# GpSimd takes the subtraction for the low part of the layer input, and all engines call their work in another order

**Profiler page.** The page is one execution under the profiler, slowest core; times in us unless marked ns, Lnnn a source line. Parts: engine busy times, 40 slices in busy tenths (PEclk is TensorE's granted clock), DMA queues, the critical chain, the costliest instruction groups (busy, mean ns, idle before and its releaser), DMA issues.

```text
span 519.6 us, 16421 instructions; the slowest of 8 cores (515.0 to 519.6 us)
## 1 busy us (share of the span) xinstructions
PE 457.4 (88%) x6478; PEld 382.9 (74%) x6502; DVE 415.0 (80%) x859; ACT 393.9 (76%) x753; POOL 368.2 (71%) x239
## 2 busy tenths in 40 slices
PE   3454799999999999999999999999999999999864
PEld 3243687788887878877888877887888788777754
DVE  2668789989989988999998899889898878764323
ACT  2433667988987988897898888889889878967643
POOL 4777868987788787788778789778876877751000
PEclk9997889999999999999999999999999999999865
DMA  5805200002130002200002200002100000000000
GB/s 173 196 24 145 53 1 23 23 3 57 49 93 3 23 21 85 74 25 0 23 23 82 64 23 23 2 26 81 44 1 3 3 2 3 3 0 3 2 1 21
DMA packets 7563, 19.53 MB, mean 38 GB/s; under 512 B 960, under 2 KB 2368, under 8 KB 6720
## 3 DMA queue, kind: packets, MB, share of 16 engines
q1 hardware_dynamic: 7488, 18.48, 12.3%
HBM read 18.21 MB, written 0.26 MB: 36 GB/s over the span
## 4 chain that ended last, share of the span: by engine, by line
PE 68%; DVE 11%; issue 10%; ACT 5%; POOL 4%; DMA 1%; SPq 0%; POOLq 0%; ACTq 0%; DVEq 0%
PE ring L1060 35%; PE pj L1060 14%; PE sc L1060 10%; PE ring L1093 4%; PE ring L1144 4%; ACT kT L521 3%; DVE t L308 2%; PE ring L1154 1%; DMA wst<-wqk_dram 1%; DVE norm_p L754 1%; DVE norm_a L752 1%; POOL t L445 1%; POOL t L425 1%; DVE xs_lo L931 1%; DVE norm_v L797 1%
## 5 line engine op out<-in xcount | busy, mean ns | idle before, releaser
L425 POOL TENSOR_TENSOR t<-t 128x1024 f32<-128x1024 f32 x48 | 113.7, 2368 | 25.1 <-DVE t L783 24.3
L445 POOL TENSOR_TENSOR t<-t,norm_r 128x1024 f32<-128x1024 f32 x48 | 91.4, 1906 | 41.3 <-DVE norm_r L763 41.3
L507 ACT ACTIVATE sq<-pj 128x512 f32<-128x512 f32 x96 | 58.2, 606 | 64.3 <-PE pj L1060 64.2
L783 DVE TENSOR_TENSOR t<-pj,rot 128x512 f32<-128x512 f32 x96 | 65.6, 684 | 17.6 <-ACT sq L507 16.3
L1060 PE MATMUL pj<-w_hi,xs_hi 128*128 128x512 f32 x96 | 46.8, 487 | 24.2 <-DVE xs_lo L931 15.5
L308 POOL TENSOR_TENSOR t<-raw,rot 128x512 f32<-128x512 f32 x48 | 61.5, 1280 | 2.4 <-ACT raw L516 2.4
L455 POOL TENSOR_TENSOR pn<-e,den 128x1024 f32<-128x1024 f32 x24 | 45.7, 1906 | 17.3 <-DVE den L850 17.3
L521 ACT ACTIVATE mixed<-ring 128x512 f32<-128x512 f32 x96 | 52.7, 613 | 3.2 <-PE ring L1060 3.2
L797 DVE TENSOR_REDUCE norm_v<-sq 128x32 f32<-128x2048 f32 x24 | 54.6, 2277 | 0.4 <-ACT sq L507 0.4
L1060 PE MATMUL ring<-mixed,wvo_sb 128*64 128x128 f32 x768 | 54.5, 285 | 0.0
L1093 PE MATMUL ring<-eye,t 128*128 128x128 f32 x384 | 54.2, 279 | 0.0
(11 more groups left out here) (125 smaller groups left out, 1138.2 us busy)
## 6 DMA issues: line engine op xcount, KB each, us to landing
wst<-wqk_dram SPq DMA_DIRECT2D x24, 256.0 KB, 3.4
wvo_sb<-wvo_dram SPq DMA_DIRECT2D x6, 1024.0 KB, 5.9
wf_sb<-wf_dram SPq DMA_DIRECT2D x6, 537.5 KB, 4.7
qsc_sb<-qsc_dram SPq DMA_DIRECT2D x6, 128.0 KB, 4.9
tab_sb<-tabs_dram SPq DMA_DIRECT2D x1, 512.0 KB, 6.7
mask_sb<-masks_dram SPq DMA_DIRECT2D x1, 384.0 KB, 3.5
aw_sb<-aw_dram SPq DMA_DIRECT2D x1, 256.5 KB, 4.9
x_sb<-x_dram SPq DMA_DIRECT2D x1, 256.0 KB, 2.9
```

Source lines behind the costliest of these rows:

```text
L425: nc.gpsimd.tensor_tensor(v, v, t2[:, g, :], ALU.add).then_inc(joined.sem, 1)
L445: nc.gpsimd.tensor_tensor(v, v, norm_r[:, g * H:g * H + H].unsqueeze(2).to_broadcast([P, H, D]), ALU.mult).then_inc(normed.sem, 1)
L507: nc.scalar.activation(sq[:, c // 2, h:h + 512], pj[c % 2][:], ACT.Square).then_inc(squared.sem, 1)
L783: last = nc.vector.tensor_tensor(t1[:, n % 2, g, h:h + 512].rearrange("p (h d) -> p h d", h=heads), bank[:].rearrange("p (h d) -> p h d", ...
```

**Old kernel.**

| | before |
|---|---|
| median of 3 runs | 522.36 us |
| the profiled execution, its own time | 521.69 us |
| its span, slowest core | 519.6 us (cores 515.0 to 519.6) |
| PE busy | 457.4 us (88%) |
| DVE busy | 415.0 us (80%) |
| ACT busy | 393.9 us (76%) |
| POOL busy | 368.2 us (71%) |
| share of the chain that ended last | PE 68%, DVE 11%, issue 10%, ACT 5%, POOL 4% |

**Reference program.**

```python
for i in range(DEPTH):                      # 6 layers
    x = attn_layer(shift_tokens(x), Wqkv[i], q_scale[i], k_scale[i], Wo[i]) + x
    x = ffn_layer(shift_tokens(x), ln_g[i], ln_b[i], W1[i], b1[i], W2[i], b2[i]) + x
# attn_layer: q, k, v = x @ Wqkv; q, k = l2norm * scale, rotary; per window of 32 queries
#             softmax over 64 keys, times v; @ Wo
# ffn_layer:  layernorm, a, gate = xn @ W1 + b1; (a * gelu(gate)) @ W2 + b2
return x0 + _L0_attn_ref(xn, ...) * silu(x)
```

**Patch.**

`input_low` goes from VectorE's list to GpSimd's (the first tile's stays on VectorE). The lists of calls of all engines, the order of `JOBS` and the banks of the ring are set anew. The instructions are otherwise the same.

```diff
-DRAIN = 7
-SLOTS = range(-3, STEPS + DRAIN)
+DRAIN = 17
+SLOTS = range(-4, STEPS + DRAIN)
 ...
@@ gpsimd
+            def input_low(n):
+                if not (valid(n) and n):
+                    return
+                pool.wait_ge(xs_hi_ready.sem, xs_hi_ready.of(n, 1))
+                nc.gpsimd.tensor_tensor(xs_lo[:, n % NT], input_of(n)[:, LEAD + P * (n % NT):LEAD + P * (n % NT) + P], xs_hi[:, n % NT].bitcast(F32),
+                                        ALU.subtract).then_inc(xs_lo_ready.sem, 1)
             for s in SLOTS:
-                turn(s + 2, 0)
+                join(s + 2, 1)
+                input_low(s + 3)
+                normalise(s + 2, 1)
+                probabilities(s + 1)
+                deviations(s)
                 next_weights_low(s + 2)
-                join(s + 2, 0)
-                turn(s + 2, 1)
-                join(s + 2, 1)
                 next_rotary(s + 5)
-                normalise(s + 2, 0)
-                probabilities(s + 1)
-                normalise(s + 2, 1)
-                deviations(s)
+                turn(s + 3, 0)
+                join(s + 3, 0)
+                turn(s + 3, 1)
+                normalise(s + 3, 0)
```

More of the change, by code:

```diff
@@ L76 @@
 BANKS = 4
[L77 to L81, removed]
+BANK = {"Q": (1, 0,),
+        "K": (1, 2,),
+        "PT": (3, 0,),
+        "MIX": (1, 0, 2, 1,),
+        "GATE": (2,),
         "VALUE": (3,),
-        "OUT": (3,),
-        "U": (2, 0,),
+        "OUT": (2,),
+        "U": (0, 3,),
         "ROWS": (1,),
-        "A_QKV": (1,),
-        "A_SCORES": (0,),
-        "A_PT": (2,),
+        "A_QKV": (3,),
+        "A_SCORES": (2,),
+        "A_PT": (1,),
@@ L89 @@
         "A_MIX": (0,),
-        "A_OUT": (1,),
+        "A_OUT": (3,),
         "MEAN": (3,),
-        "VAR": (1,),
+        "VAR": (3,),
         "SPREAD": (1,),
-        "ATTN": (3,)}
+        "ATTN": (0,)}
 JOBS = []
 for s in SLOTS:
[L98 to L111, removed]
-             ("A_OUT", s - 4, 0),
[L113 to L122, removed]
+    JOBS += [("A_QKV", s, 0),
+             ("MIX", s - 3, 0),
+             ("MIX", s - 3, 1),
+             ("VALUE", s - 4, 0),
+             ("MIX", s - 3, 2),
+             ("MIX", s - 3, 3),
+             ("OUT", s - 4, 0),
+             ("U", s - 3, 0),
+             ("U", s - 3, 1),
+             ("ROWS", s - 2, 0),
+             ("ATTN", s - 3, 0),
+             ("Q", s - 1, 0),
+             ("A_SCORES", s, 0),
+             ("A_OUT", s - 4, 0),
+             ("MEAN", s - 3, 0),
+             ("A_MIX", s - 2, 0),
+             ("A_PT", s - 1, 0),
+             ("Q", s - 1, 1),
+             ("VAR", s - 3, 0),
+             ("K", s - 1, 0),
+             ("K", s - 1, 1),
+             ("PT", s - 2, 0),
+             ("SPREAD", s - 3, 0),
+             ("PT", s - 2, 1),
+             ("GATE", s - 3, 0)]
@@ L699, in _ @@
             for s in SLOTS:
+                mixed_out(s - 1, 1)
+                mixed_out(s - 1, 2)
+                mixed_out(s - 1, 3)
+                exponentials(s)
+                values_out(s - 1, 0)
+                values_out(s - 1, 1)
+                rows_high(s)
+                next_weights_high(s + 1)
+                input_high(s + 2)
+                queries(s + 1, 0)
+                warm_exp(s - 1)
                 square(s + 2, 0)
-                rows_high(s)
+                centred_squares(s - 1)
                 causal_pT(s + 1)
+                causal_exp(s + 2)
                 square(s + 2, 1)
                 copy_out(s + 2, 0)
-                queries(s + 1, 0)
                 queries(s + 1, 1)
-                centred_squares(s - 1)
+                causal_mixed(s)
+                keys(s + 1, 0)
+                keys(s + 1, 1)
                 square(s + 2, 2)
@@ L710, in _ @@
                 probabilities_high(s, 1)
-                next_weights_high(s + 2)
-                keys(s + 1, 0)
                 square(s + 2, 3)
-                keys(s + 1, 1)
                 copy_out(s + 2, 1)
-                mixed_out(s, 0)
-                mixed_out(s, 1)
                 gelu(s - 1, 0)
-                mixed_out(s, 2)
-                mixed_out(s, 3)
+                causal_qkv(s + 3)
                 gelu(s - 1, 1)
                 gelu(s - 1, 2)
-                warm_exp(s)
-                causal_exp(s + 2)
-                values_out(s, 0)
+                mixed_out(s, 0)
                 rows_in(s + 1)
[L727 to L731, removed]
             nc.scalar.activation(warm[:, STEPS + 2:STEPS + 3], warm[:, 0:1], ACT.Silu)
@@ L974, in causal_add @@
                                         ALU.add).then_inc(a_y_ready, 1)
-            def input_low(n):
-                if valid(n) and n:
-                    split_low(n)
             dve.wait_ge(s_x, 16)
@@ L1010, in _ @@
             for s in SLOTS:
[L1011 to L1045, removed]
+                gated_values(s, 1)
+                norms(s + 3, 0)
+                gated_values(s, 2)
+                norms(s + 3, 1)
+                norms(s + 3, 2)
+                norms(s + 3, 3)
+                norms(s + 3, 4)
+                norms(s + 3, 5)
+                norms(s + 3, 6)
+                norms(s + 3, 7)
+                norms(s + 3, 8)
@@ new lines, in _ @@
+                rope(s + 3, 2)
+                rope(s + 3, 3)
+                layer_output(s)
+                sums(s + 2)
+                rows_low(s + 2)
+                reciprocals(s + 2)
+                residual(s + 1)
+                causal_max(s + 4)
+                centre(s + 1)
+                causal_bias(s + 4)
+                rope(s + 4, 0)
+                variances(s + 1)
+                causal_reciprocal(s + 4)
+                rope(s + 4, 1)
+                causal_normalise(s + 4)
@@ L1048, in _ @@
+                standardise(s + 1)
+                affine(s + 1)
+                probabilities_low(s + 2, 0)
+                probabilities_low(s + 2, 1)
+                sums_of_squares(s + 4)
+                maxima(s + 3)
+                causal_add(s - 14)
+                gated_values(s + 1, 0)
             for t in range(NT):
@@ L1317, in _ @@
             for s in SLOTS:
[L1318 to L1335, removed]
-                causal_out(s - 4)
[L1337 to L1351, removed]
+                causal_project(s)
+                scores(s - 2, 2)
+                scores(s - 2, 3)
+                mix(s - 3, 0)
+                hidden(s - 4, "VALUE")
+                mix(s - 3, 2)
+                shift(s - 2)
+                ffn_out(s - 4)
+                values(s - 3, 0)
@@ new lines, in _ @@
+                values(s - 3, 1)
+                transpose_rows(s - 2)
+                attend(s - 3, 0)
+                attend(s - 3, 1)
+                transpose_qk(s - 1, 0, 0)
+                project(s, 0)
+                causal_scores(s)
+                causal_out(s - 4)
+                mean(s - 3)
+                project(s, 1)
+                causal_mix(s - 2)
+                causal_transpose(s - 1)
+                transpose_qk(s - 1, 0, 1)
+                variance(s - 3)
+                transpose_qk(s - 1, 1, 0)
@@ L1354, in tables @@
+                transpose_qk(s - 1, 1, 1)
+                project(s, 2)
+                transpose_p(s - 2, 0)
+                spread(s - 3)
+                transpose_p(s - 2, 1)
+                project(s, 3)
+                scores_open(s - 1)
+                hidden(s - 3, "GATE")
+                scores(s - 1, 0)
+                scores(s - 1, 1)
 def tables():
```

**Predicted.** TensorE was taken to bound the middle, so only its idle time could shrink: 522.4 - 9 (rope and key waits) - 2 (next layer's first projection) + 4 (new small waits) = 515.4 us. Predicted 515 us, range 505 to 526.

**Effect.** Slower: a run takes 0.79% more time than it did.

The changed kernel took 525.44 us (524.39 to 526.84, 5 runs) against 521.69 us for the kernel before in the same comparison: ratio 1.0079, 95% interval 1.0053 to 1.0104. It is slower by 0.8%, where 515 us was forecast.

What follows compares the result with a forecast made beforehand.

Steps and rivals of the forecast that it cites:

- TensorE bounds the middle and the change takes no matmul away: Middle: TensorE busy 17.49 of 18.14 us per ordinary slot, so only its idle time, about 15.7 us, can be gained.
- the waits for the rope and for the keys: Middle: third projection's wait for the rope, 6.2 us, and scores' wait for evacuated keys, 6.6; about 9 of 12.8 go.
- the two more that the prediction counted: Middle: two more transposes between the first projections and the third, helping remove the wait for the rope.
- the wait at the next layer's first projection: From ffn_out to the next layer's first projection: more TensorE work between and earlier norms save another 2 us.
- 4 us of new small waits: Loss set against the gains: tight lists seldom lose a wait without finding another, about 4 us.
- 9 + 2 - 4 = 7: Prediction's terms: 9 us from rope and key waits, 2 at the next first projection, less 4 of new waits.
- nothing net for filling and draining, where one step's latency rules and its instructions are unchanged: Start and end of the kernel: no net change in time.
- VectorE and GpSimd both have room for the subtraction: VectorE loses 6.7 us, which only loosens it; GpSimd, busy 81.12 of 100 us, takes perhaps 9 us and has room.
- The way that was named for a slower kernel: xs_lo late on GpSimd in every slot: 24 steps wait about 0.7 us more, about 535 us; slower given chance 0.12.

**Why the prediction was wrong.**

The changed kernel took 525.4 us where 515 was forecast and the kernel before took 521.7. The main cause of the measured outcome is that the new order put TensorE's instruction fetches on top of weight loads. In four places, near 60, 140, 176 and 360 us, TensorE ran out of instructions, for 3.6 to 5.9, 1.9 to 2.2, 0.8 to 1.6 and 0.8 to 1.3 us. All such stalls of over 0.4 us that were counted, in every kernel of this case, stand where a block of 256 instructions ends, 153 of 153. Within or behind each of the first two the granted clock fell to its lower level on all eight cores, for 10 us and for 3 to 7. With only the loads of the value, output and some feed-forward weights issued later, and all work kept, the kernel took 516.7 us instead of 525.4; with the loads of the last four layers cut to almost nothing, 519.0. Not every stall went in these runs: with the loads moved one of 1.3 to 2.7 us stayed near 176 us and a new one of up to 1.7 us came near 78 us, and with the loads cut the one near 60 us stayed. The kernel before had one such stall, of 1.5 to 2.4 us near 60 us, and took 520.8 with its loads moved.

- That TensorE bounds the middle and the change takes no matmul away: right. Its busy time over the whole kernel is 457.4 and 457.3 us.
- That the waits for the rope and for the keys go, worth about 9 us: right, and too low. Both went, with 4.7 + 5.8 us on core 0 between 90 and 440 us, and so did nearly all of the wait at the next layer's first projection and of the one at the mean, 2.5 and 1.9 us, for which 2 us were set. About 15 us of idle time of the old order disappeared from the middle. The new list has three transposes between the first projection and the third where the old one had two, so one more and not the two more that the prediction counted.
- That 4 us of new small waits come: too low. The waits for VectorE's `x_lo` before the query transposes (5.6 us over the 19 steps, mean of the cores, with waits under 0.15 us counted), for ScalarE's `mixed` before the feed-forward output (3.3) and for GpSimd's low part of the weights (1.2) sum to 10.1 us. Putting two jobs of the ring in other banks to remove the second only moved it to the next call (527.3 us). With the loads moved, what is left of the gain in the middle, from the first projection of step 4 to that of step 23, is 3.5 us, 347.7 against 351.2, where the terms of the prediction gave 9 + 2 - 4 = 7. Only 0.7 of the 3.5 us is idle time, from 14.6 to 13.9 us: the stalls that stay cost 2.7 us. The other 2.9 us are busy time, 333.7 us for the same matmuls instead of 336.6, which no step of the prediction has and no run explains.
- The step that failed is "nothing net for filling and draining, where one step's latency rules and its instructions are unchanged", with the belief behind it that waits between engines are all that an order can change. The filling, from the first projection of step 0 to that of step 4, rose by 4.3 us, from 72.2 to 76.5, and lost this again when the loads were moved. TensorE's idle time in it rose by 1.1 us, from 20.6 to 21.7, with 2.7 us more of stalls and less of other waits; its busy time rose by 3.2 us, with the clock at its lower level for 25.6 us instead of 13.7. In the middle the stalls took 5.2 us as a mean of the cores, against 0.2 before, and a dip of the clock. The draining fell by 3.0 us, which was not forecast either.
- That VectorE and GpSimd both have room for the subtraction: right in the middle, where putting it back on VectorE changed nothing (347.7 and 347.8 us). In the filling it was wrong: on GpSimd it stands behind the first step's normalise and join, and with the loads moved and the subtraction on VectorE the kernel took 513.9 us instead of 516.7, though the intervals of the two overlap; 2.3 us of that lie before step 4 in the profiled execution. Both sizes were low: the prediction put 24 x 0.28 = 6.7 us on VectorE, where the 24 took 10.9 us, at a mean of 0.456, and one of them stays; the 23 on GpSimd took 10.4 us, where about 9 were set.
- The way that was named for a slower kernel, `xs_lo` late in every slot, did not happen. It was late in step 1 alone. (Its price was also added up wrongly: 24 x 0.7 us on 522.4 gives 539 us, not 535.)

The predicted 515 us is close to what the kernel does without its collisions, 516.7 us, but that is luck: the sum got there with twice the gain in the middle that was measured (7 against 3.5 us) and none in the draining.

The filling can be taken apart further. The kernel before loses 2.4 us of it (72.2 to 69.8) both with its later loads moved and with them cut to almost nothing, in the one step with its stall: the load beside it was touched in both runs, and with it cut the fetch started 1.2 us earlier and the stall was 1.1 us shorter. With the loads moved in both, the new order's filling is 2.4 us longer (72.2 against 69.8), and this goes when the subtraction is put back on VectorE (69.9).

Open: why the draining is 3.0 us shorter. TensorE stood at the lower clock for 8.9 us of it instead of 16.5 and was idle for 14.7 us instead of 16.1, but the kernel before with its loads moved had 13.3 us at the lower clock and drained in 77.1 us all the same. Why the middle's busy time is shorter in the new order is open too, and so is the stall near 176 us with the loads moved, since moving loads by other amounts was not tried.

**What to carry to other kernels.**

Look in the waits for the releaser "issue" inside a group of equal instructions, and lay the "instruction" queue of the DMA view beside the weight loads: where a packet of TensorE's instructions starts only as a load ends, move the load and not the instruction order. Calls with many tiny matmuls use a block up fastest, here 106 matmuls and their weight loads in 1.30 us, so no large load should be in flight there. A reordering moves loads and fetches against each other, so that its time can come out wrong even where its waits are forecast well: moving loads alone was worth 8.7 us here, 1.7%. Give the range that much.

**What the runs showed of the hardware.**

- A fetch of 16 KB started late when weight loads of 1 MB and 0.5 MB were in flight: at 59.5 us behind these loads, at 57.3 with them issued later, for the same matmuls at the same time. The packet itself was not slower: it took 0.92 us behind the loads and 0.93 us without. In the kernel before, a load of 256 KB in place of one of 4 KB put a fetch off by 1.2 us.
- TensorE's instructions were fetched one block of 256 ahead and no more. In the 48 core traces with all rows each of the 2544 fetches started between 34 instructions before and 256 after the start of the block ahead of the one that it brings (median 64), so that a fetch that is late by more than the rest of that block stops TensorE.
- TensorE's clock fell from 2.4 to 1.2 GHz for 3 to 7 us on all eight cores, within 2 us of the end of the 2 us stall near 140 us; on core 0 TensorE had worked for 46.6 of the 49 us before it. In the kernel with small loads, without that stall, it fell there on none.
- A small operation on VectorE can be held until the GpSimd instruction beside it ends. The one that follows the sum of squares in the norms took 0.9 to 1.3 us in 18 of 24 steps of the kernel before, and there it ended within 0.04 us after GpSimd's product `t<-raw,rot`, which runs for 1.28 us. In the kernel after it took 0.17 us in the 19 steps in which GpSimd stood idle, waiting for the norms. First before, then after, core 0 (ns: least, median, most):

```profile
L807 DVE TENSOR_SCALAR norm_v<-norm_v x24: 181/1278/1326, 25.9 to 451.7; 128x32 f32<-128x32 f32 x24
```

```profile
L817 DVE TENSOR_SCALAR norm_v<-norm_v x24: 169/172/374, 25.4 to 454.6; 128x32 f32<-128x32 f32 x24
```

This one line fell from 24.5 to 5.0 us in all, of the 37 us that VectorE's busy time lost; the subtraction, of which one call stays, fell from 10.9 to 1.0 us. "GPSIMD Engine Reference" of the Trainium skill, section "1. Specifications", says that GpSimd's way to the on-chip memory is shared with VectorE, with contention for VectorE's instructions in a two-port mode or with two inputs there. The operation above has one input; which mode it ran in, no row shows. What these 37 us are worth to the kernel, no run shows either: TensorE, and not VectorE, bounds the middle.
